# A fused attention and FFN layer: first weights on ACT's DMA queue, another order of steps at the front and before the FFN

## The edit

- ACT's own DMA queue issues the loads of W_V and of head 0's W_QK of group 0, before ACT's first step. SP's queue issues the four pieces of x one after the other, then the mask and head 1's W_QK.
- The norm is applied on DVE by `scalar_tensor_tensor` with the deviation as a broadcast tensor operand, in place of `tensor_scalar` with two scalars.
- At the front the orders of PE, ACT, DVE and POOL change: N(2) before NA(1); L(1)'s fills before L(1), L(3) ahead of QK(0,0); POOL splits W_QK of head 0 after all four deviations; V(0,3) goes from behind S(0,3) to between S(0,1) and S(0,2) on PE.
- For head 1 POOL issues 4 of the 16 moves and SP 12; head 0 stays at 8 and 8.
- Before the FFN, AE(14,1) goes ahead of AE(15,1) and of L(4) on ACT and DVE, O(14,1) ahead of O(15,1) on PE; a few UP and HI steps change places on ACT and DVE.

```diff
--- before.py
+++ after.py
@@ -41,14 +41,15 @@
 HW = Q // HALVES
 LAST = H - 1
 BY_HALF = LAST - 1
-POOL_FROM, POOL_HEADS = 2, 2
+POOL_FROM = (2, 3)
+POOL_HEADS = len(POOL_FROM)
 WARM_UP = 12
 
 PE_BEFORE = [
-    ("FILL", 0, 2), ("L", 0, 0), ("L", 1, 0), ("FILL", 1, 3), ("V", 0, 0), ("V", 0, 1), ("L", 2, 0), ("QK", 0, 0), ("L", 3, 0),
-    ("V", 0, 2), ("QK", 0, 1), ("QK", 0, 2), ("S", 0, 0), ("S", 0, 1), ("S", 0, 2), ("S", 0, 3), ("V", 0, 3), ("QK", 1, 0),
+    ("FILL", 0, 2), ("L", 0, 0), ("FILL", 1, 3), ("L", 1, 0), ("V", 0, 0), ("V", 0, 1), ("L", 2, 0), ("L", 3, 0), ("QK", 0, 0),
+    ("V", 0, 2), ("QK", 0, 1), ("QK", 0, 2), ("S", 0, 0), ("S", 0, 1), ("V", 0, 3), ("S", 0, 2), ("S", 0, 3), ("QK", 1, 0),
     ("QK", 1, 1), ("V", 1, 0), ("V", 1, 1), ("S", 1, 0), ("QK", 1, 2), ("S", 1, 1), ("V", 1, 2), ("S", 1, 2), ("S", 1, 3),
-    ("QK", 2, 0), ("QK", 2, 1), ("QK", 2, 2), ("V", 1, 3),
+    ("QK", 2, 0), ("QK", 2, 1), ("V", 1, 3), ("QK", 2, 2),
 ]
 PE_HEAD = [
     ("S", 0, 0), ("S", 0, 1), ("AV", -2, 0), ("AV", -2, 1), ("S", 0, 2), ("S", 0, 3), ("AV", -2, 2), ("AV", -2, 3), ("V", 0, 0),
@@ -58,17 +59,17 @@
     ("S", 15, 0), ("S", 15, 1), ("AV", 13, 0), ("AV", 13, 1), ("S", 15, 2), ("S", 15, 3), ("AV", 13, 2), ("AV", 13, 3),
     ("T", 15, 0), ("T", 15, 1), ("O", 13, 0), ("O", 13, 1), ("AV", 15, 0), ("AV", 15, 1), ("T", 15, 2), ("AV", 14, 0),
     ("O", 15, 0), ("T", 15, 3), ("T", 15, 4), ("AV", 15, 2), ("O", 14, 0), ("T", 15, 5), ("AV", 14, 1), ("AV", 15, 3),
-    ("AV", 15, 4), ("AV", 15, 5), ("L", 4, 0), ("O", 15, 1), ("O", 14, 1), ("UP", 0, 0), ("UP", 0, 1), ("UP", 0, 2),
+    ("AV", 15, 4), ("AV", 15, 5), ("L", 4, 0), ("O", 14, 1), ("O", 15, 1), ("UP", 0, 0), ("UP", 0, 1), ("UP", 0, 2),
     ("UP", 0, 3), ("UP", 0, 4), ("UP", 0, 5), ("DN", 0, 0), ("L", 5, 0), ("DN", 0, 1), ("DN", 0, 2), ("DN", 0, 3), ("DN", 0, 4),
     ("UP", 1, 0), ("UP", 1, 1), ("UP", 1, 2), ("UP", 1, 3), ("DN", 0, 5), ("UP", 1, 4), ("UP", 1, 5), ("DN", 1, 0),
     ("DN", 1, 1), ("DN", 1, 2), ("DN", 1, 3), ("DN", 1, 4), ("DN", 1, 5),
 ]
 ACT_BEFORE = [
-    ("W", 0, 0), ("L", 0, 0), ("W", 0, 1), ("L", 1, 0), ("V", 0, 0), ("L", 2, 0), ("V", 0, 1), ("L", 3, 0), ("QK", 0, 0),
-    ("V", 0, 2), ("QK", 0, 1), ("QK", 0, 2), ("S", 0, 0), ("S", 0, 1), ("W", 0, 2), ("S", 0, 2), ("W", 0, 3), ("V", 0, 3),
+    ("W", 0, 0), ("L", 0, 0), ("W", 0, 1), ("L", 1, 0), ("V", 0, 0), ("L", 2, 0), ("L", 3, 0), ("V", 0, 1), ("QK", 0, 0),
+    ("V", 0, 2), ("QK", 0, 1), ("QK", 0, 2), ("S", 0, 0), ("W", 0, 2), ("S", 0, 1), ("S", 0, 2), ("W", 0, 3), ("V", 0, 3),
     ("S", 0, 3), ("QK", 1, 0), ("QK", 1, 1), ("W", 0, 4), ("V", 1, 0), ("V", 1, 1), ("QK", 1, 2), ("W", 0, 5), ("S", 1, 0),
     ("S", 1, 1), ("W", 1, 4), ("V", 1, 2), ("S", 1, 2), ("PH", 0, 0), ("QK", 2, 0), ("S", 1, 3), ("PH", 0, 1), ("QK", 2, 1),
-    ("QK", 2, 2), ("PH", 0, 2), ("V", 1, 3), ("PH", 0, 3), ("W", 1, 5),
+    ("V", 1, 3), ("QK", 2, 2), ("PH", 0, 2), ("PH", 0, 3), ("W", 1, 5),
 ]
 ACT_HEAD = [
     ("S", 0, 0), ("S", 0, 1), ("W", 0, 4), ("W", 0, 5), ("S", 0, 2), ("S", 0, 3), ("AE", -2, 0), ("V", 0, 0), ("QK", 1, 0),
@@ -77,31 +78,31 @@
 ACT_AFTER = [
     ("S", 15, 0), ("S", 15, 1), ("S", 15, 2), ("S", 15, 3), ("AE", 13, 0), ("T", 15, 0), ("T", 15, 1), ("PH", 14, 0),
     ("PH", 14, 1), ("PH", 14, 2), ("PH", 14, 3), ("AE", 15, 0), ("T", 15, 2), ("AE", 14, 0), ("T", 15, 3), ("T", 15, 4),
-    ("T", 15, 5), ("SIG", 0, 0), ("AE", 15, 1), ("L", 4, 0), ("AE", 14, 1), ("UP", 0, 0), ("UP", 0, 1), ("UP", 0, 2),
-    ("HI", 0, 0), ("HI", 0, 1), ("UP", 0, 3), ("UP", 0, 4), ("HI", 0, 2), ("UP", 0, 5), ("HI", 0, 3), ("HI", 0, 4), ("L", 5, 0),
+    ("T", 15, 5), ("SIG", 0, 0), ("AE", 14, 1), ("AE", 15, 1), ("L", 4, 0), ("UP", 0, 0), ("UP", 0, 1), ("HI", 0, 0),
+    ("UP", 0, 2), ("HI", 0, 1), ("UP", 0, 3), ("UP", 0, 4), ("HI", 0, 2), ("UP", 0, 5), ("HI", 0, 3), ("HI", 0, 4), ("L", 5, 0),
     ("UP", 1, 0), ("UP", 1, 1), ("HI", 0, 5), ("HI", 1, 0), ("HI", 1, 1), ("UP", 1, 2), ("UP", 1, 3), ("HI", 1, 2),
     ("HI", 1, 3), ("UP", 1, 4), ("UP", 1, 5), ("HI", 1, 4), ("HI", 1, 5),
 ]
 DVE_BEFORE = [
-    ("N", 0, 0), ("N", 1, 0), ("NA", 0, 0), ("NA", 1, 0), ("N", 2, 0), ("L", 0, 0), ("L", 1, 0), ("N", 3, 0), ("NA", 2, 0),
-    ("V", 0, 0), ("NA", 3, 0), ("L", 2, 0), ("V", 0, 1), ("L", 3, 0), ("QK", 0, 0), ("V", 0, 2), ("QK", 0, 1), ("S", 0, 0),
-    ("QK", 0, 2), ("S", 0, 1), ("TR", 0, 0), ("TR", 0, 1), ("S", 0, 2), ("S", 0, 3), ("TR", 0, 2), ("V", 0, 3), ("TR", 0, 3),
-    ("QK", 1, 0), ("QK", 1, 1), ("S", 1, 0), ("R", 0, 0), ("V", 1, 0), ("V", 1, 1), ("QK", 1, 2), ("S", 1, 1), ("TR", 1, 0),
-    ("TR", 1, 1), ("S", 1, 2), ("S", 1, 3), ("V", 1, 2), ("TR", 1, 2), ("QK", 2, 0), ("TR", 1, 3), ("R", 1, 0), ("QK", 2, 1),
-    ("QK", 2, 2), ("V", 1, 3),
+    ("N", 0, 0), ("N", 1, 0), ("NA", 0, 0), ("N", 2, 0), ("NA", 1, 0), ("L", 0, 0), ("N", 3, 0), ("L", 1, 0), ("NA", 2, 0),
+    ("NA", 3, 0), ("V", 0, 0), ("L", 2, 0), ("V", 0, 1), ("L", 3, 0), ("QK", 0, 0), ("V", 0, 2), ("QK", 0, 1), ("S", 0, 0),
+    ("QK", 0, 2), ("S", 0, 1), ("TR", 0, 0), ("S", 0, 2), ("TR", 0, 1), ("S", 0, 3), ("TR", 0, 2), ("V", 0, 3), ("TR", 0, 3),
+    ("QK", 1, 0), ("QK", 1, 1), ("S", 1, 0), ("V", 1, 0), ("R", 0, 0), ("V", 1, 1), ("QK", 1, 2), ("S", 1, 1), ("TR", 1, 0),
+    ("S", 1, 2), ("TR", 1, 1), ("S", 1, 3), ("V", 1, 2), ("TR", 1, 2), ("QK", 2, 0), ("TR", 1, 3), ("QK", 2, 1), ("R", 1, 0),
+    ("V", 1, 3), ("QK", 2, 2),
 ]
 DVE_HEAD = [
     ("S", 0, 0), ("V", -1, 1), ("S", 0, 1), ("TR", 0, 0), ("TR", 0, 1), ("S", 0, 2), ("S", 0, 3), ("TR", 0, 2), ("TR", 0, 3),
-    ("AE", -2, 0), ("V", 0, 0), ("R", 0, 0), ("QK", 1, 0), ("O", -2, 0), ("QK", 1, 1), ("O", -2, 1), ("QK", 1, 2),
+    ("AE", -2, 0), ("V", 0, 0), ("QK", 1, 0), ("O", -2, 0), ("R", 0, 0), ("QK", 1, 1), ("O", -2, 1), ("QK", 1, 2),
 ]
 DVE_AFTER = [
     ("S", 15, 0), ("V", 7, 3), ("S", 15, 1), ("S", 15, 2), ("R", 15, 0), ("S", 15, 3), ("R", 15, 1), ("AE", 13, 0),
     ("T", 15, 0), ("T", 15, 1), ("O", 13, 0), ("AE", 15, 0), ("O", 13, 1), ("T", 15, 2), ("AE", 14, 0), ("O", 15, 0),
-    ("T", 15, 3), ("T", 15, 4), ("O", 14, 0), ("N", 4, 0), ("T", 15, 5), ("NA", 4, 0), ("AE", 15, 1), ("L", 4, 0),
-    ("AE", 14, 1), ("O", 15, 1), ("O", 14, 1), ("N", 5, 0), ("UP", 0, 0), ("UP", 0, 1), ("UP", 0, 2), ("NA", 5, 0),
-    ("HI", 0, 0), ("HI", 0, 1), ("UP", 0, 3), ("UP", 0, 4), ("HI", 0, 2), ("HI", 0, 3), ("HI", 0, 4), ("L", 5, 0), ("UP", 0, 5),
-    ("UP", 1, 0), ("UP", 1, 1), ("HI", 0, 5), ("HI", 1, 0), ("HI", 1, 1), ("UP", 1, 2), ("UP", 1, 3), ("OUT", 0, 0),
-    ("HI", 1, 2), ("UP", 1, 4), ("HI", 1, 3), ("UP", 1, 5), ("HI", 1, 4), ("HI", 1, 5), ("OUT", 1, 0),
+    ("T", 15, 3), ("T", 15, 4), ("O", 14, 0), ("N", 4, 0), ("T", 15, 5), ("NA", 4, 0), ("AE", 14, 1), ("AE", 15, 1),
+    ("L", 4, 0), ("O", 14, 1), ("O", 15, 1), ("UP", 0, 0), ("N", 5, 0), ("UP", 0, 1), ("HI", 0, 0), ("UP", 0, 2), ("HI", 0, 1),
+    ("NA", 5, 0), ("UP", 0, 3), ("UP", 0, 4), ("HI", 0, 2), ("HI", 0, 3), ("HI", 0, 4), ("L", 5, 0), ("UP", 0, 5), ("UP", 1, 0),
+    ("UP", 1, 1), ("HI", 0, 5), ("HI", 1, 0), ("HI", 1, 1), ("UP", 1, 2), ("UP", 1, 3), ("OUT", 0, 0), ("HI", 1, 2),
+    ("UP", 1, 4), ("HI", 1, 3), ("UP", 1, 5), ("HI", 1, 4), ("HI", 1, 5), ("OUT", 1, 0),
 ]
 
 TURNS_LAST = [[(0, 0, 2, 0), (1, 0, 2, 2 * P)], [(3, 1, 2, 0), (2, 1, 2, P)],
@@ -299,7 +300,7 @@
             return QT * h + j
 
         def moves_at(n, b):
-            return 16 * NB * (NB * n - (NB - POOL_FROM if b < POOL_HEADS else 0))
+            return 16 * NB * (NB * n - (NB - POOL_FROM[b] if b < POOL_HEADS else 0))
 
         def ff_at(u, f):
             return FT * u + f
@@ -415,20 +416,20 @@
             return flat(probsT[name])[rows(f), n * HW:(n + 1) * HW]
 
 
+        def load_w(eng, part, g):
+            src = wo[g] if part == "o" else wqkv[g][:, {"qk_0": slice(0, QKW), "qk_1": slice(QKW, 2 * QKW),
+                                                        "v": slice(2 * QKW, 2 * QKW + VW)}[part]]
+            eng.dma_start(w_raw(part), src).then_inc(w_in[part], 16)
+
         def move(eng, t, a, c):
 
             eng.dma_start(turned[t % 2][c * BLK:(c + 1) * BLK, a * ROW:(a + 1) * ROW],
-                          probs[t % 2][a * BLK:(a + 1) * BLK, c * ROW:(c + 1) * ROW]).then_inc(moved_by_pool[t] if t < POOL_HEADS and a >= POOL_FROM else moved[t % 2], 16)
+                          probs[t % 2][a * BLK:(a + 1) * BLK, c * ROW:(c + 1) * ROW]).then_inc(moved_by_pool[t] if t < POOL_HEADS and a >= POOL_FROM[t] else moved[t % 2], 16)
 
         @block.sync
         def _(sp):
             def load_x(n):
                 sp.dma_start(arena[:, n * LB * D:(n + 1) * LB * D], xk[n]).then_inc(x_in[n], 16)
-
-            def load_w(part, g):
-                src = wo[g] if part == "o" else wqkv[g][:, {"qk_0": slice(0, QKW), "qk_1": slice(QKW, 2 * QKW),
-                                                            "v": slice(2 * QKW, 2 * QKW + VW)}[part]]
-                sp.dma_start(w_raw(part), src).then_inc(w_in[part], 16)
 
```

(34 more changed lines are left out.)

## What the kernel has to compute

```python
x = x + attn(layernorm(x), W_K, W_Q, W_V, W_O)          # x: (4, 1024, 256), 16 heads of 128, fp32
x = x + ffn(layernorm(x), w1, w2, w3)                   # hidden size 704

def attn(x, ...):
    k, q, v = (einsum('ihd,bpd->biph', W, x) for W in (W_K, W_Q, W_V))
    masked = einsum('biph,biqh->biqp', k, q) * tril - 1e10 * (1 - tril)
    z = einsum('biqp,biph->biqh', softmax(masked / sqrt(128)), v)
    return einsum('df,bqf->bqd', W_O, z.transpose(...).reshape(b, pos, -1))

def ffn(x, w1, w2, w3):                                 # weights quantised to -1, 0, 1
    return bitlinear(sigmoid(bitlinear(x, w1)) * bitlinear(x, w2), w3)
```

## Baseline

| | before |
|---|---|
| time, median of 3 runs | 294.84 us (294.81 to 294.91) |
| profiled execution, its own time | 294.59 us |
| its span, slowest core | 292.8 us (cores: 291.6 to 292.8) |
| granted TensorE clock | 1.0 (mean of each core 0.998 to 1.0) |
| busy: PE, PE loads, DVE, ACT, POOL | 97%, 87%, 75%, 64%, 64% of the span |
| chain that ended last: PE, DVE, POOL, issue, ACT, DMA | 86%, 4%, 4%, 3%, 2%, 1% |

### One profiled run, no edit

One profiled execution on the slowest core, in us unless ns is written; L12 is line 12 of the kernel. 1 busy time (PEld: TensorE's weight loads), 2 busy tenths in 40 slices (PEclk: granted clock), 3 DMA queues, 4 the chain that ended last, 5 costly groups with the idle time before them and its releaser, 6 DMA issues.

```text
span 292.8 us, 5274 instructions; the slowest of 8 cores (291.6 to 292.8 us)
## 1 busy us (share of the span) xinstructions
PE 282.7 (97%) x1776; PEld 255.1 (87%) x1776; DVE 218.5 (75%) x445; ACT 187.6 (64%) x363; POOL 187.6 (64%) x159
## 2 busy tenths in 40 slices
PE   7798999999999999999999999999999999899995
PEld 7777988788989998998989898999999989798994
DVE  4958688787786878686877777777868786576874
ACT  2357587868677666766767667667675657664452
POOL 3603849692909789796969697969697817281100
PEclk9999999999999999999999999999999999999999
DMA  6851655586745444546545354765252414200002
GB/s 147 252 149 37 163 126 149 126 236 151 213 116 127 112 105 131 132 118 188 135 129 127 99 123 129 178 157 125 72 134 71 113 47 113 67 2 1 2 0 72
DMA packets 19594, 34.23 MB, mean 117 GB/s; under 512 B 4592, under 2 KB 6640, under 8 KB 19568
## 3 DMA queue, kind: packets, MB, share of 16 engines
q1 hardware_dynamic: 19056, 32.59, 43.5%
q0 software_dynamic: 512, 1.31, 1.7%
HBM read 13.70 MB, written 0.52 MB: 49 GB/s over the span
## 4 chain that ended last, share of the span: by engine, by line
PE 86%; DVE 4%; POOL 4%; issue 3%; ACT 2%; DMA 1%; ACTq 0%; DVEq 0%; POOLq 0%
PE pj L791 44%; PE scores L791 17%; PE z_bank L905 16%; PE scores L937 4%; PE pj L947 2%; POOL probsT_lo L542 2%; PE scores L873 1%; PE z_bank L890 1%; POOL arena L420 1%; DMA arena<-xk 1%; DVE scores L725 1%; PE pj L858 1%; DVE arena L706 1%; ACT probs L623 1%; DVE stats L695 0%
## 5 line engine op out<-in xcount | busy, mean ns | idle before, releaser
L542 POOL TENSOR_TENSOR probsT_lo<-arena,probsT_hi 128x1024 fp32r<-128x1024 f32 (+3 forms) x60 | 92.2, 1566 | 54.0 <-ACT probsT_hi L634 54.0
L623 ACT ACTIVATE probs<-scores,neg_max 128x256 f32<-128x256 f32 (+3 forms) x60 | 47.7, 795 | 29.1 <-DVE neg_max L725 29.1
L725 DVE CUSTOM_DVE_ANT_0 scores<-scores,hidden_keys 128x256 f32<-128x256 f32 (+1 forms) x64 | 52.6, 825 | 14.0 <-PE scores L791 13.9
L734 DVE STREAM_TRANSPOSE probs<-probs 128x256 f32<-128x256 f32 (+3 forms) x60 | 50.6, 843 | 14.2 <-ACT probs L623 14.1
L634 ACT ACTIVATE probsT_hi<-arena 128x1024 fp32r<-128x1024 f32 (+3 forms) x60 | 42.3, 733 | 0.0
L791 PE MATMUL pj<-xT_hi,w_qk_hi 128*128 128x512 f32 x96 | 38.4, 400 | 0.5 <-POOL w_qk_lo L506 0.5
L791 PE MATMUL pj<-xT_lo,w_qk_hi 128*128 128x512 f32 x96 | 37.8, 394 | 0.0
L791 PE MATMUL pj<-xT_hi,w_qk_lo 128*128 128x512 f32 x96 | 37.4, 390 | 0.0
L791 PE MATMUL pj<-w_v_hi,xT_hi 128*128 128x256 f32 x128 | 36.3, 283 | 0.4 <-DVE xT_lo L676 0.3
L791 PE MATMUL pj<-w_v_hi,xT_lo 128*128 128x256 f32 x128 | 36.2, 283 | 0.0
L791 PE MATMUL pj<-w_v_lo,xT_hi 128*128 128x256 f32 x128 | 36.1, 282 | 0.0
(11 more groups left out here) (112 smaller groups left out, 696.9 us busy)
## 6 DMA issues: line engine op xcount, KB each, us to landing
arena<-probs SPq DMA_DIRECT2D x224, 80.0 KB, 2.1
raw_qkv<-wqkv SPq DMA_DIRECT2D x24, 256.0 KB, 3.8
raw_ff<-w SPq DMA_DIRECT2D x3, 704.0 KB, 6.8
raw_o<-wo SPq DMA_DIRECT2D x8, 256.0 KB, 3.3
raw_ff<-w SPq DMA_DIRECT2D x2, 640.0 KB, 6.2
arena<-probs POOLq DMA_DIRECT2D x16, 80.0 KB, 2.8
arena<-xk SPq DMA_DIRECT2D x4, 256.0 KB, 4.4
stream<-xq SPq DMA_DIRECT2D x1, 512.0 KB, 5.4
```

The costliest lines, as they stand in the source:

```text
L542: gp.tensor_tensor(turned_probs("lo", r), cells_of(turned[h % 2], r), turned_probs("hi", r).bitcast(f32), ALU.subtract).then_inc(pl_done, 1)
L623: sc.activation(cells_of(probs[h % 2][:, :], i), by_cell(src), ACT.Exp, bias=neg_max[:, h, i:i + 1], scale=-1.0, accum_out=row).then_inc(s ...
L725: ve.tensor_tensor_reduce(out=tile, in0=tile, in1=hidden_keys[:, S - keys_of(i):], scale=1.0, scalar=LARGEST, op0=ALU.add, op1=ALU.min, ac ...
L734: ve.transpose(own, own).then_inc(tr_done, 1)
```

## A guess before measuring

PE was taken to bound the kernel except at the start, first heads and turn to the FFN. Gains 1.0 + 0.6 + 0.4 + 1.1 = 3.1 us, less 0.3: 294.8 - 2.8 = 292.0 us, range 290.8 to 293.4.

## Timing with the edit

Slower: a run takes 1.1% more time than it did.

| | before | after |
|---|---|---|
| time, median | 294.82 us (294.81 to 294.91) | 298.24 us (297.04 to 298.46) |
| ratio to before, 95% interval | | 1.0108 (1.0094 to 1.0123) |
| span, slowest and fastest core of the profiled execution | 292.8 and 291.6 us | 296.5 and 293.0 us |
| granted TensorE clock, mean of each core | 0.998 to 1.0 | 0.986 to 1.0 |
| x(0)'s, x(1)'s statistics begin on DVE | 3.4 to 3.9, 4.5 to 5.0 us | 4.3 to 6.1, 6.2 to 8.5 us |

A forecast was written before the change was run, and what follows sets the result against it.

The forecast's parts named there:

- the step that priced them: Start: W_V and W_QK loads sharing DMA engines land x(0), x(1) up to 1 us later; moving two weights gives some back.
- Two engines in each other's way: Start: second norm takes 1.76 us while POOL makes w_v_lo, first 0.73; other DVE form should avoid it: 1.0 us net.
- The turn to the FFN: Before the FFN: O(14,1) runs while head 15's z is split, UP starts after L(4)'s low part: about 1.1 us gained.
- V(0,3) and the four moves: First heads: V(0,3) fills the scores' wait for the exponential, 0.6 us; four fewer POOL moves end w_qk_lo's wait, 0.4 us.
- the 0.3 us that it took off for all reordered lists together: Whole kernel: 0.3 us deducted from the summed gain for new waits in reordered lists.
- The way to a slower kernel that the prediction named: x(0), x(1) over 2 us late; V(0,3) delays head 0's moves, PE waits at head 2: 295.6 us; slower: 0.05.

## Review

### Why the prediction was wrong

**The main cause.** The loads of W_V and W_QK on ACT's queue cost 4.1 us: the changed kernel takes 298.24 us with them and 294.12 us with the same weights back on SP's queue between the pieces of x. The forecast, 292.0 us and faster, failed in the step that priced them. It granted that x(0) and x(1) might land up to 1 us later and took the moving away of the weights as partly paying for that. On the critical path is x(1): DVE takes its statistics before it applies the norm of x(0), and its own norm leads to L(1), behind which PE's first real product stands. Its statistics began at 4.5 to 5.0 us before and at 6.2 to 8.5 after, 1.7 us later on the earliest core and 3.5 on the latest. On the slowest core the first real product began at 13.76 us with the weights on ACT's queue, at 10.90 with them back on SP's. The second queue brought little rate of its own. The stretches from 4 to 6 and 6 to 8 us on core 0 (the last two columns are DMA share and GB/s), before the change:

```profile
4.00:6.00 2.00, 2.00 (x11) 2.00 (x11) 1.71 (x8) 0.00 (x0) 0.53 (x2) 1.00 0.80 104
6.00:8.00 2.00, 2.00 (x14) 1.85 (x13) 1.32 (x6) 0.63 (x1) 1.44 (x4) 1.00 0.85 247
```

and after it:

```profile
4.00:6.00 2.00, 2.00 (x11) 2.00 (x11) 0.62 (x2) 0.46 (x1) 0.00 (x0) 1.00 0.96 176
6.00:8.00 2.00, 1.94 (x10) 1.75 (x9) 0.38 (x3) 0.17 (x1) 0.93 (x2) 1.00 0.98 302
```

With 145 and 114 GB/s in the first 4 us, that is 1.28 MB moved by 8 us before and 1.41 MB after, a tenth more, from engines that were 0.80 and 0.85 busy already (over the first 8 us the mean of the eight cores went from 171 to 191 GB/s). What was in front decided, and SP's queue had had x(0) and x(1) in front. With ACT's loads issued only after x(1) had landed, and SP's order that of the change, x(1) was back at 4.5 to 5.3 us. Bytes beside x count at least as bytes ahead of it: x(0), x(1) and both weights are 1.05 MB, and when x(1)'s statistics began after the change, a core had moved 1.07 to 1.28 MB on the four earlier cores and 1.44 to 1.55 MB on the four late ones (rate times time from the stretches; 0.58 to 0.81 MB before). So on the late cores bytes queued behind x(1) had also gone in front of its last ones; why, no run here shows. The Trainium skill (DMA: Bandwidth & Descriptors, "Issuing engines are not separate DMA queues") says that DMAs started by several engines run on the same 16 DMA engines and interleave, and that starting them from more engines saves only the time of issuing. The runs agree in direction: 256 KB of weights on ACT's queue gave 296.10 us, 512 KB gave 298.24.

**What it missed behind that.** The prediction counted neither an idle PE nor a lower clock. On the slowest core PE waited 3.79 us for the first norm, its granted clock then stood at 0.50 (1.2 GHz) from about 12.0 to 18.8 us, and this core took 1.0 us longer from the first V product to the FFN than one with an equally late x that more fill products had kept at full clock (261.47 against 260.43 us). A dip that was over by about 16.0 us cost another core nothing in that stretch (260.30). Of the whole 3.4 us this is the smaller part; with the added fills the median time did not change measurably (298.14 us), and in five of nine executions a core still fell to a mean clock of 0.986 or 0.987.

**Two engines in each other's way: seen rightly, cured wrongly.** The prediction read the 1.76 us of the second norm, against 0.73 for the first, as DVE and POOL hindering each other, and counted 1.0 us net for the new form of instruction. The new form is held up just the same: 0.85 us with no split beside it, 1.51 with POOL's w_v_lo beside it for 0.8 us, 1.89 with w_qk_lo beside it in full, which is 1.0 us more than alone, as it was for the old form (1.76 against 0.73). The Trainium skill (SBUF — State Buffer, "Who interferes with whom") has both halves: `tensor_scalar` in its two-port modes contends with GpSimd, and so does a DVE instruction with two SBUF inputs against a GpSimd instruction that reads SBUF. If the broadcast deviation counts as an input, the norm became one of the second kind, and by that page nothing was to be gained; the trace agrees, with 1.89 against 0.85 us. That the old form was in such a mode no run here shows.

With the weights back on SP's queue the second norm did take only 0.85 to 1.25 us, as N(2), now ahead of it, let most or all of w_v_lo go first; but it began at 8.4 to 9.3 us and not at 7.0 to 7.5, and the first real product of the slowest core came at 10.90 us, where it was 10.96 before: nothing gained. The new orders of the front, with this form, cost 0.8 us: without the ACT loads the kernel takes 294.12 us with them and 293.30 us without, and the time from V(0,0) to S(0,0) is 10.8 us with them and 9.9 without. POOL's split of W_QK, now behind all four deviations, falls beside the last norm, and PE, with L(3) ahead of QK(0,0), waits 0.75 us for it. Which share is the form's and which the order's wasn't tried by itself. Beside the late x the new front is the better one, by some 0.7 us: the kernel before with only the loads moved took 300.44 us, 2.2 more than the changed kernel, and 1.45 of that are the later parts of the change, which it lacks. In it the second norm ran beside both of POOL's splits and took 2.73 us.

**The turn to the FFN: right, less what it cost behind.** Counted at 1.1 us, measured at 1.2: from the last AV product to the first UP product PE took 3.22 us before and 2.03 after, as O(14,1) fills the time in which head 15's z is split. But from UP to the end PE then took 0.3 us longer (20.9 us before, 21.3 after; 21.2 with the later parts of the change alone), which the prediction had only in the 0.3 us that it took off for all reordered lists together.

**V(0,3) and the four moves: over-counted.** They were to bring 0.6 and 0.4 us, by the waits that they remove. Loads and front left as before, they and the turn together brought 1.45 us (294.75 to 293.30). By the timelines the stretch from S(0,0) to UP became 1.7 us shorter, 1.2 of it the turn, so that the two together are worth about 0.5. The two waits did go, and others came up behind: PE's "issue" wait ahead of head 0's output projection, which starts 0.1 us after DVE has made z's low part and so waits for it, went from 0.16 to 0.86 us when POOL no longer held PE up by 0.48 just before it. A wait that is followed soon by another can be removed in full and give back little.

**The sum.** With the loads undone first and the front second, the parts are +4.1 for the loads, +0.8 for the new orders and norm of the front, -1.45 for the rest: +3.5 us, and 3.4 were measured. They are differences of neighbouring runs and so add up by construction; in another order the loads and the front would get other shares (the loads alone cost 5.7 us in the kernel before). The way to a slower kernel that the prediction named had the right start, x over 2 us late by shared DMA engines. Its second half, PE waiting for head 0's moves at head 2, did not come: the stretch from S(0,0) to UP was 1.35 us shorter. It was given too small a chance, and put at 295.6 us where 298.24 came.

### What to carry to other kernels

In this kernel a second queue changed the order in which bytes land and hardly the speed: ask first which operand the first real work waits for, and put nothing beside it while the DMA engines are already busy. With x(0) and x(1) first and the weights behind them the changed kernel takes 294.12 us, with the weights at x's side 298.24, with the weights too late 296.17. Before a wait is counted as a gain, look which wait ends next behind it. And whether another form of an instruction ends a conflict of two engines is read from its duration beside the other engine, not from the form.

### What the runs showed of the hardware that had not been expected

- The lateness is not shared evenly. In the changed kernel's profiled execution x(1) was late on four cores (8.0 us and more on 0, 2, 5 and 7) and less so on the others (6.2 to 6.9 us), and in other executions other cores had the low clock. The time is that of the slowest, so it takes the latest of eight.
- An idle stretch of PE of 3.09 us (the wait for w_v_lo) was followed by a clock of 0.50, one of 1.8 us in the run without ACT's loads was not.
- POOL's subtraction took 1.26 to 1.28 us beside a norm of 256 rows that was stretched from 0.85 to 1.89 us, so DVE had nearly all of the delay. Where DVE applied two such norms one behind the other (2.69 us, in the changed kernel on cores 0, 2, 5 and 7), POOL's split took 1.52 to 1.54 us.
